# Two transformer layers in one kernel: order of the causal triangles, and of the work between the layers

**Trace summary.** One profiled execution on the slowest core, in us unless ns is written; L12 is line 12 of the kernel. 1 busy time (PEld: TensorE's weight loads), 2 busy tenths in 40 slices (PEclk: granted clock), 3 DMA queues, 4 the chain that ended last, 5 costly groups with the idle time before them and its releaser, 6 DMA issues.

```text
span 1421.9 us, 28588 instructions
## 1 busy us (share of the span) xinstructions
PE 1294.7 (91%) x10154; PEld 1087.0 (76%) x10154; DVE 997.4 (70%) x1915; ACT 880.4 (62%) x2349; POOL 738.0 (52%) x901
## 2 busy tenths in 40 slices
PE   5668999999999997996999999999999999987995
PEld 4557887887888885665888888988888888875663
DVE  3646666666666685675788877887877878876665
ACT  4446665665666674564666767666766766676554
POOL 1186876786687732455354434444443444443665
PEclk8889999999999999998999999999999999999998
DMA  9011110201101102001000200001000000000000
GB/s 318 15 45 27 58 46 16 67 17 38 24 16 46 24 2 82 1 1 49 1 1 1 72 1 1 2 34 39 2 1 1 24 1 2 1 1 1 16 16 30
DMA packets 15210, 40.50 MB, mean 28 GB/s; under 512 B 3040, under 2 KB 7648, under 8 KB 14048
## 3 DMA queue, kind: packets, MB, share of 16 engines
q1 hardware_dynamic: 15072, 38.69, 8.8%
HBM read 28.20 MB, written 2.10 MB: 21 GB/s over the span
## 4 chain that ended last, share of the span: by engine, by line
PE 78%; DVE 8%; ACT 6%; issue 5%; POOL 2%; SPq 1%; DMA 1%; ACTq 0%; DVEq 0%; POOLq 0%
PE ps L917 68%; PE ps L1022 5%; PE ps L1133 2%; PE ps L1158 2%; ACT y L487 1%; PE ps L1044 1%; DVE fhf L715 1%; DVE ft L709 1%; POOL fhl L527 1%; DVE bnst L476 1%; DMA rawpe<-in_w0pe 1%; ACT fhh L622 1%; DVE p L1700 1%; ACT fsig L654 0%; DVE y L688 0%
## 5 line engine op out<-in xcount | busy, mean ns | idle before, releaser
L1549 DVE TENSOR_TENSOR pTl<-ps,pTh 128x1024 f16<-128x1024 f32 (+3 forms) x128 | 105.3, 823 | 127.5 <-ACT pTh L1282 127.5
L527 POOL TENSOR_TENSOR fhl<-fhf,fhh 128x512 fp32r<-128x512 f32 x64 | 81.5, 1275 | 138.0 <-ACT fhh L622 137.9
L834 POOL TENSOR_TENSOR swp<-swp,sinq 64x1024 f32<-64x1024 f32 x31 | 76.6, 2472 | 117.3 <-DMA swp<-qf 117.2
L1264 ACT ACTIVATE E<-ps,negm 128x512 f32<-128x512 f32 (+3 forms) x256 | 132.2, 527 | 3.2 <-DVE negm L1543 3.0
L1344 ACT ACTIVATE E<-ps,negm 128x128 f32<-128x128 f32 (+3 forms) x256 | 132.6, 531 | 0.0
L1282 ACT ACTIVATE pTh<-ps 128x1024 f16<-128x1024 f32 (+3 forms) x128 | 90.0, 703 | 62.5 <-PE ps L1022 60.5
L1543 DVE TENSOR_REDUCE negm<-ps 128x2 f32<-128x1024 f32 (+3 forms) x128 | 104.8, 818 | 23.3 <-PE ps L917 20.5
L917 PE MATMUL ps<-mask,identb 128*128 128x128 bf16 x512 | 118.1, 231 | 0.0
L874 POOL TENSOR_TENSOR rfin<-oss,rl 128x2 f32<-128x2 f32 x64 | 14.3, 224 | 194.9 <-ACT osq L1377 194.9
L1686 DVE TENSOR_REDUCE negm<-ps 128x2 f32<-128x256 f32 (+3 forms) x128 | 104.7, 818 | 14.5 <-PE ps L917 14.1
L917 PE MATMUL ps<-kTh,qh 128*128 128x256 f32 (+2 forms) x256 | 103.1, 403 | 11.1 <-ACT qf L1274 9.9
(11 more groups left out here) (247 smaller groups left out, 5101.6 us busy)
## 6 DMA issues: line engine op xcount, KB each, us to landing
swp<-qf SPq DMA_DIRECT2D x64, 128.0 KB, 2.3
wraw<-in_ffn SPq DMA_DIRECT2D x8, 768.0 KB, 4.5
raw<-in_w1qkv SPq DMA_DIRECT2D x4, 1024.0 KB, 4.8
rawabs<-in_ffn_abs SPq DMA_DIRECT2D x3, 1024.0 KB, 14.7
xraw<-in_xT SPq DMA_DIRECT2D x4, 512.0 KB, 7.9
rawqn<-in_w0qn SPq DMA_DIRECT2D x4, 512.0 KB, 4.9
rawo<-in_w0o SPq DMA_DIRECT2D x4, 512.0 KB, 5.9
y<-in_x SPq DMA_DIRECT2D x1, 2048.0 KB, 12.7
```

What stands on the lines that cost most here:

```text
L527: nc.gpsimd.tensor_tensor(fhl[:, e], fhf[:, e % 2], r(fhh[:, e]), ALU.subtract).then_inc(f.hl, 1)
L834: nc.gpsimd.tensor_tensor(swp[64:128, w], swp[64:128, w], sinq[64:128, :].unsqueeze(1).broadcast_to([64, 2, S]), ALU.mult).then_inc(s_rope ...
L1264: last = nc.scalar.activation(E0[:, n % 2, j, 0:kw(i)], o[:, 0:kw(i)], ACT.Exp, bias=negm[:, n % 4, j:j + 1], accum_out=lsum[:, n % 8, j:j ...
L1549: nc.vector.tensor_tensor(pTl0[:, n % 3, :, 0:width], o[:, :, 0:width], pTh0[:, n % 3, :, 0:width], ALU.subtract).then_inc(a0.tpl, 1)
```

**Old kernel.**

- time, median of 3 runs: 1427.57 us (1425.63 to 1427.85)
- profiled execution, its own time: 1423.75 us
- its span: 1421.9 us
- TensorE busy: 1294.7 us (91%)
- VectorE, ScalarE, GpSimd busy: 997.4, 880.4, 738.0 us
- triangles (`ps<-mask,identb`): 512 products, 118.1 us, 231 ns each

**Task.**

```python
def forward(x):                       # x: (4, 512, 256)
    x = layernorm(x + mla(x))         # 16 heads, latent keys and values of 64 + 64 rope
    x = layernorm(x + ffn0(x))        # silu(x Wu) * (x Wg), Wd; ternary weights, 1024 wide
    x = layernorm(x + diff_attn(x))   # layer 1
    x = layernorm(x + ffn1(x))
    return x

def mla(x):                           # layer 0
    q = rms(x @ Wqa) @ Wqb            # 16 heads, 128 plain + 64 rope
    c, kpe = split(x @ Wkva)          # k and v of every head come from rms(c)
    s = where(causal, -inf, q @ k.T * 192 ** -0.5)
    return softmax(s) @ v @ Wo

def diff_attn(x):                     # layer 1: 8 pairs of query heads, 4 pairs of key heads
    q, k, v = split(x @ Wqkv.T + b)
    p1 = softmax(causal(q1 @ k1.T * 128 ** -0.5))
    p2 = softmax(causal(q2 @ k2.T * 128 ** -0.5))
    o = (p1 - lam * p2) @ v
    return (rms(o) * subln_w * (1 - lambda_init)) @ out_w.T + out_b
```

**Patch.** Three things are done. In both attentions, the three products of both heads or maps come first, and the triangles last. Where both groups lie in one bank, only the first opens the bank (`start`), and one product of 256 columns with a doubled mask adds both triangles. Between the layers, projection parts 0 to 3 (batch 0) are issued as soon as the last residual add is done, and the transposes of the last batch after them; ScalarE and VectorE make the last high and low half after they have read parts 0 and 1.

```diff
-        mask = sb("common", "mask", [P, P], BF16)
+        mask = sb("common", "mask", [P, 2, P], BF16)
...
+            def masked(big, i):
+                if not big:
+                    o = ps[:, 2, :].rearrange("p (j n) -> p j n", j=2)
+                    return mm(o[:, :, bass.ts(i, P)], identb[:], mask[:], False, True)
+                mm(ps[:, 0, bass.ts(i, P)], identb[:], mask[:, 0], False, True)
+                return mm(ps[:, 1, bass.ts(i, P)], identb[:], mask[:, 1], False, True)
...
                 for j in range(2):       # scores0
                     o = ps[:, j, :] if n % 2 == 0 else ps[:, 2, bass.ts(j, 256)]
-                    three(o[:, 0:width], qh0[...], ql0[...], kTh[:, keys], kTl[:, keys], True, False)
-                    last = mm(o[:, bass.ts(i, P)], identb[:], mask[:], False, True)
-                last.then_inc(a0.scores, 1)
+                    three(o[:, 0:width], qh0[...], ql0[...], kTh[:, keys], kTl[:, keys], n % 2 == 0 or j == 0, False)
+                masked(n % 2 == 0, i).then_inc(a0.scores, 1)
...
                 # scores1: the same, with two banks in odd units
...
             else:                        # end of the feed-forward part of layer 0
-                transposes(POST, B - 1)  # TensorE
-                xt_high(B - 1)           # ScalarE
-                xt_low(B - 1)            # VectorE
...
-            pe.wait_ge(f0.xl[POST], B)
+            pe.wait_ge(f0.xl[POST], B - 1)
+            pe.wait_ge(f0.add, B)
             for n in SLOTS_1:            # FIRST1 = -7; slot n has part n + 7
+                if n == FIRST1 + 4:
+                    transposed(pe, f0, POST, B - 1, 2)
...
             for n in SLOTS_1:            # ScalarE
+                if n == FIRST1 + 2:
+                    xt_high(act, f0, B - 1)
...
             for n in SLOTS_1:            # VectorE
+                if n == FIRST1 + 2:
+                    xt_low(dve, f0, B - 1)
```

More of the change, by code:

```diff
@@ L210, in build @@
         rl = sb("common", "rl", [P, 8, 2], F32)
-        ffabs = sb("common", "ffabs", [P, 4], F32)
+        ffabs = sb("common", "ffabs", [P, 8], F32)
         bnst = sb("common", "bnst", [P, 2, TB, 6], F32)
@@ L217, in build @@
         minus = sb("common", "minus", [P, TB], F32)
-        ffneg = sb("common", "ffneg", [P, 4], F32)
         where["kt"] = where["common"]
@@ L507, in transposed, with xt_high, xt_low @@
             last.then_inc(f.xt[w], 1)
+        def xt_high(act, f, b):
+            act.wait_ge(f.xt[POST], b + 1)
+            at = 2 * (ring_of(False)[1][("post", b)] % 2)
+            nc.scalar.activation(xTh[:, :, bass.ts(b, S)], ps[:, at:at + 2, :], ACT.Copy).then_inc(f.xh[POST], 1)
+        def xt_low(dve, f, b):
+            dve.wait_ge(f.xh[POST], b + 1)
+            at, w = 2 * (ring_of(False)[1][("post", b)] % 2), bass.ts(b, S)
+            nc.vector.tensor_tensor(xTl[:, :, w], ps[:, at:at + 2, :], r(xTh[:, :, w]), ALU.subtract).then_inc(f.xl[POST], 1)
         def ffn_pool(pool, f, rms):
@@ L605, in ffn_pe @@
                 squares(B - 1)
-            else:
-                transposes(POST, B - 1)
         def ffn_act(act, f, rms, early=None):
             order, place = ring_of(rms)
[L612 to L615, removed]
             def high(n):
@@ L647, in ffn_act @@
                     if b >= 2 and e == 0 and not rms:
-                        xt_high(b - 2)
+                        xt_high(act, f, b - 2)
                     act.wait_ge(f.ug, n + 1)
@@ L668, in ffn_act @@
             else:
-                xt_high(B - 2)
+                xt_high(act, f, B - 2)
                 early(NE)
                 normalize(act, f, POST, B - 1)
-                xt_high(B - 1)
         def ffn_dve(dve, f, rms, early=None):
             order, place = ring_of(rms)
[L677 to L680, removed]
             def add(b):
@@ L705, in ffn_dve @@
                     if b >= 2 and e == 0 and not rms:
-                        xt_low(b - 2)
+                        xt_low(dve, f, b - 2)
                     at = 2 * (place[("chunk", n)] % 2)
@@ L726, in ffn_dve @@
             if not rms:
-                xt_low(B - 2)
+                xt_low(dve, f, B - 2)
             add(B - 1)
@@ L1009, in scores0 @@
                     o = ps[:, j, :] if n % 2 == 0 else ps[:, 2, bass.ts(j, 256)]
-                    three(o[:, 0:width], qh0[:, n // 8 % 2, h, q], ql0[:, n // 8 % 2, h, q], kTh[:, keys], kTl[:, keys], True, False)
-                    last = mm(o[:, bass.ts(i, P)], identb[:], mask[:], False, True)
-                last.then_inc(a0.scores, 1)
+                    three(o[:, 0:width], qh0[:, n // 8 % 2, h, q], ql0[:, n // 8 % 2, h, q], kTh[:, keys], kTl[:, keys], n % 2 == 0 or j == 0, False)
+                masked(n % 2 == 0, i).then_inc(a0.scores, 1)
             def transposes0(n):
@@ L1123, in scores1 @@
                     o = ps[:, j, :] if n % 2 else ps[:, 2, bass.ts(j, 256)]
-                    three(o[:, 0:width], qh1[:, h, j, q], ql1[:, h, j, q], kh1[:, b % 2, j, 0:width], kl1[:, b % 2, j, 0:width], True, False)
-                    last = mm(o[:, bass.ts(i, P)], identb[:], mask[:], False, True)
-                last.then_inc(a1.scores, 1)
+                    three(o[:, 0:width], qh1[:, h, j, q], ql1[:, h, j, q], kh1[:, b % 2, j, 0:width], kl1[:, b % 2, j, 0:width], n % 2 == 1 or j == 0, False)
+                masked(n % 2 == 1, i).then_inc(a1.scores, 1)
             def transposes1(n):
@@ L1446, in _ @@
             nc.vector.tensor_copy(identb[:], ident[:]).then_inc(s_msk, 1)
-            nc.vector.tensor_copy(mask[:], maskf[:]).then_inc(s_msk, 1)
+            nc.vector.tensor_copy(mask[:], maskf[:].unsqueeze(1).broadcast_to([P, 2, P])).then_inc(s_msk, 1)
             nc.vector.tensor_copy(blockones[:], blockonesf[:]).then_inc(s_msk, 1)
@@ L1536, in ffn_scales0 @@
                 scale_step(nc.vector.tensor_tensor(ffscale[:, 7:8], ffscale[:, 6:7], ffscale[:, 2:3], ALU.mult))
-                scale_step(nc.vector.tensor_scalar(ffneg[:, 0:3], ffscale[:, 3:6], -1.0, None, ALU.mult))
+                scale_step(nc.vector.tensor_scalar(ffabs[:, 4:7], ffscale[:, 3:6], -1.0, None, ALU.mult))
             def maxima0(n):
@@ L1594, in ternary0 @@
                     dve.wait_ge(a0.ffw, 6 * g + part - 1)
-                nc.vector.tensor_scalar(tmp, src, ffneg[:, m:m + 1], None, ALU.is_lt).then_inc(a0.fstep, 1)
+                nc.vector.tensor_scalar(tmp, src, ffabs[:, 4 + m:5 + m], None, ALU.is_lt).then_inc(a0.fstep, 1)
                 dve.wait_ge(a0.fstep, 6 * g + part + 1)
```

**Estimate beforehand.** TensorE was taken to bound both attentions. Score order 18 + 4 + 1 - 2 = 21 us, 17 after waits, plus 7 us from the handover, gave a forecast of 1404 us, range 1393 to 1417.

**Effect.** New time over old: 0.9828, so faster.

The changed kernel took 1402.7 us (median of 4 runs, 1400.5 to 1405.47) against 1427.71 us (4 runs, 1425.63 to 1428.71): a ratio of 0.9828, 95% interval 0.9807 to 0.9849. The profiled execution has a span of 1400.3 us, 21.6 us less than before.

The account below looks back on a forecast made before the run.

Parts of the forecast that it names:

- 17 us from the score order: Both attentions: savings in TensorE's queue sum to 21 us, of which 17 remain after some turn into waits.
- 7 us from the handover between the layers: Between the layers: four early parts, about 1.4 us each, fit into TensorE's waits of 7.3 and 2.4 us; 7 us taken.
- That TensorE bounds both attentions: Middle of both attentions: TensorE busy 452 of 480 and 567 of 580 us, so queue savings nearly all come off the time.
- 4 of 21 us lost to waits: Both attentions: of 21 us saved in queue, some turns into waits for row maxima and evicted banks, leaving 17.
- 0.07 us in each of 256 units: Both attentions: second head's products directly follow the first's, without the loss behind a short triangle; 18 us in all.
- 1 us more in layer 0 for the wide triangle: Layer 0's one-bank units: one 256-column product for two triangles saves less than in layer 1, as transposes follow; 1 us.
- 4 us for one wide triangle instead of two in layer 1's one-bank units: Layer 1: nothing is lost behind a 256-column product, saving another 0.07 us in each of 64 units, 4 us.
- The 2 us set aside for two triangles in a row: Both attentions: two triangles in a row may cost 0.02 us in 128 units, 2 us back.
- the feared hold-up of the last batch by the copies of parts 0 and 1: Handover, in the case against: copies of the early parts hold up the last batch's transposed halves; no separate size given.
- The way to the other side: TensorE's queue had hidden slack, evictions pace both attentions, early copies delay the last batch: 1431 us; chance of slower 0.03.

**Why the prediction was right, and which of its terms were not.**

The prediction was 1404 us, with 17 us from the score order and 7 us from the handover between the layers, and a range of 1393 to 1417. The time was 1402.7 us. By the stages of the two profiled executions the score order gave 12.7 us (3.8 in layer 0, 8.9 in layer 1) and the handover 8.0, together 20.7 of the forecast 24. The mechanism held; the score order's share was sized too large, above all in layer 0. That the time itself came within 1.3 us is in part luck: the medians moved 25.0 us, the spans of the profiled executions 21.6, and the profiled execution of the kernel before was some 4 us faster than its median.

In what follows, a unit is 128 query rows with two heads or maps; its two score groups lie in two PSUM banks (a two-bank unit) or, in every second unit, in one (a one-bank unit). A block is the time from a unit's first score product to that of the eighth unit after it.

**Main cause.** A bf16 triangle of 128 columns makes the 4-byte product behind it start some 0.07 us late. The change takes one such place out of every unit, between its two heads or maps, and a second one out of 64 units of layer 1, and it lets four projection parts run while TensorE would wait for the last norm. With the score order alone the kernel took 1408.26 us, with the handover alone 1415.97 us.

What shows the 0.07 us: in the old order with all 512 triangles widened from 128 to 256 columns the kernel took 1427.9 us, against 1427.81 for the kernel before (ratio 1.0013, 0.9998 to 1.0028), and in layer 1 0.24 us passed from a triangle to the second product behind it instead of 0.25. So the added columns are nearly free there, and what a longer product hides is what costs. The profile's rows of the weight loads (PEld) name the hidden step, here in layer 1 of the kernel before, behind a triangle that starts at 1006.90 us:

```profile
1006.91 0.20 PEld L917 LDWEIGHTS ps<-kh,qh 128*128 128x128 f32 x1
1006.94 0.37 PE L917 MATMUL ps<-kh,qh 128*128 128x256 f32 x1
1007.03 0.19 PEld L917 LDWEIGHTS ps<-kl,qh 128*128 128x128 f32 x1
1007.15 0.19 PEld L917 LDWEIGHTS ps<-kh,ql 128*128 128x128 f32 x1
```

From the start of the first 4-byte load to that of the next pass 0.12 us, and 0.12 us as well behind a triangle of 256 columns. The short triangle fills 0.06 us of them, the wide one 0.11. In front of transposes, whose operands have 4 bytes too, the next load follows after 0.06 us already (medians of layer 0), and there the short triangle loses nothing. That the hidden step is the load of 4-byte weights is still read from these starts, which are the profile's; no run changed the load itself.

The Trainium skill, page "TensorE: Matmul & The Clock Gate", section "LDWEIGHTS (loading the stationary operand)", puts a weight load at its columns divided by 1.2, in ns. By that, an estimate of mine is 107 ns for 128 columns, about twice the 53 ns that 128 columns stream at 2.4 GHz. The trace agrees in kind: one triangle of 128 columns costs 0.13 us of queue with what it delays, one of 256 columns 0.12, two of 128 columns 0.19. The recorded lengths differ from the page's figure, 95 ns for a triangle's load and 187 to 196 for a 4-byte one, and the measurement decides; loads of 187 ns do stand 0.12 us apart without a loss, so the recorded length is not the price either.

**That TensorE bounds both attentions, so that queue time comes off the time, with 4 of 21 us lost to waits.** Right. TensorE's busy time fell by 5.9 us in layer 0's attention and by 10.9 in layer 1's, 16.8 together, and its idle time there grew by 2.1 and 2.0 us. What was too large is the 21, not the loss. Layer 1's attention went from 602.6 to 593.7 us in the changed kernel, and to 593.4 with the score order alone. Every second block gave 0.8 us, the blocks between them, in which weights are prepared, 0.7 and 0.3 in turn (39.4 to 38.7, 39.6 to 39.3).

**0.07 us in each of 256 units, alike in both layers, and 1 us more in layer 0 for the wide triangle.** This step was sized too large for layer 0: its attention got 3.8 us shorter, not the 9 that 128 units of 0.07 make. Three things took the rest.

- The steady blocks saved 0.4 us, or 0.05 per unit. The one-bank units saved 0.08 each, from their first score product to the second product behind the scores. In three of the four two-bank units of a block the scores got 0.05 us shorter, and TensorE then stood 0.05 us longer in front of the next query projection, which writes a bank that ScalarE still read.
- With that projection moved behind the transposes, in the old order and in the new, the wait was gone, the two-bank units saved 0.05 to 0.07 too, and TensorE's busy time in layer 0's attention fell by 7.1 us instead of 5.9. Still only 3.4 us came off it (447.6 to 444.2), since the idle time grew by 3.7 us, 3.2 of it in the first two blocks and in the two behind new folded weights.
- In the changed kernel the first block got 1.1 us longer (34.9 to 36.0), with 1.4 us more idle time, of which the next one made up half a microsecond. The second of the two blocks behind new folded weights got 1.1 us longer too (35.1 to 36.2). In that one the granted clock was 0.91, where it was 0.95 before; with the score order alone it was 0.91 again, and with the old order and the new handover 0.95. Why the clock fell lower there stays open.

The wide triangle gave layer 0 next to nothing in its queue: behind it come transposes, in front of which a short triangle had cost little, and from the last triangle to the second transpose 0.18 us became 0.23, which eats the 0.06 us that the second triangle took.

**4 us for one wide triangle instead of two in layer 1's one-bank units, 1 us in layer 0.** Right in mechanism, a little too high: with two products of 128 columns back in those units, layer 1's attention took 2.4 us longer, layer 0's 0.5, and the kernel 3.5 us (1406.21 us). In layer 1 the queue's own share is 0.07 us per unit, as predicted. The 2 us set aside for two triangles in a row did not show: such units of layer 1 got 0.06 to 0.09 us shorter, where 0.07 less 0.02 was the forecast.

**The handover gives 7 us.** It gave 8.0 us (23.3 to 15.3). The early parts covered the wait for the norm, and the feared hold-up of the last batch by the copies of parts 0 and 1 did not come: ScalarE had made the high halves of parts 0 and 1 by 656.41 us and then stood idle for 1.43 us until the transposes were done, VectorE stood idle for 1.55 us ahead of the low half, and TensorE waited just 0.18 us ahead of part 6 and 1.02 us ahead of the first scores. It also made nothing worse behind it: with the handover alone, layer 1's attention took 602.8 us against 602.6.

**The way to the other side**, that evictions set the pace and the time ends at 1431 us, did not happen in any run with either half of the change.

The halves add up but for the clock. The spans of the profiled executions moved 21.6 us with both, 15.9 with the score order alone and 10.0 with the handover alone. Of the 4.3 us between them, 3 are a block of layer 0 in which the clock did not fall with the score order alone, and 1.4 the handover, which took 13.9 us alone and, partly at the lower clock, 15.3 in the changed kernel. Why the clock fell in one execution and not in another stays open.

**What to carry to other kernels.**

Where a short product of a small type stands between 4-byte products, read its price from its start to the start of the second product behind it, not from its own length. In this kernel a product of 128 columns cost as much queue there as one of 256; lengths between them were not tried. Put such products together, make one of them where the output lies in one bank, and keep long products next to each other. Size such a saving for every kind of successor apart: in front of transposes one wide triangle instead of two gave 0.01 us a unit, in front of projections 0.07. Count on giving some of it back where the engine waits for others anyway. And look at what TensorE stands in front of: moving one projection by one place in the slot, off a bank that ScalarE still read, took 23.5 us off the old kernel (1425.1 to 1401.63), nearly as much as the whole change.

**What the runs showed that was not expected.**

- Adding 128 columns to each of 512 products changed the median by 0.1 us (1427.9 us against 1427.81), and by the interval of the ratio by 4 us at most.
- TensorE's granted clock did not fall in the same places in each execution. In the kernel before, TensorE waited 3.02 us ahead of 222.67 us for layer 0's projection, and the clock of the stretch from 220 to 225 us was 0.84; with the score order alone it waited 1.57 us at the same projection, and the clock stayed at 1.00, the upper level of 2.4 GHz.
- The idle time in the handover was 1.42 us in all four kernels with the early parts. In the changed kernel products of 512 columns behind it came 0.43 us apart from 650.15 to 653.14 us, the pace of the lower level of 1.2 GHz, before the distance fell to 0.24, and so they did with two triangles in the one-bank units; the handover took 15.3 us in both. With the handover alone, and with the new order and the moved projection, they came 0.23 us apart from the start, and it took 13.9 us. What made the difference was not tried.
- The same wait had another length in two executions of the same layer 0 code (the block with it took 34.7 and 31.8 us; in four other kernels it took 35.1 to 35.2).
